# Two causal key tiles as one attention step, in a three-layer attention kernel with a new interleave

### Which function is being tuned?

```python
# B, S, SK, D, H = 4, 512, 77, 128, 16
x = layer0(x, ctx)          # cross attention (77 keys, mask), output rows, norm with scale and shift
for y in one block:
    x = x + attend(norm1(x), norm1(x), causal=True) @ sa_wo + sa_bo     # self attention, 512 keys
    x = x + attend(norm2(x), ctx, causal=False) @ ca_wo + ca_bo         # cross attention, 77 keys
    x = x + gelu(norm3(x) @ fc1_w + fc1_b) @ fc2_w + fc2_b

def attend(q, k, v, causal):           # after rotary turning of q and k
    s = einsum('blhd,bmhd->bhlm', q, k)
    if causal:
        s = where(tril, s, -inf)
    return einsum('bhlm,bmhd->blhd', softmax(s), v)
```

### Which lines change?

In SELF the third and fourth key tile (256 and 128 queries wide) become one step of 384 columns: one exponent instruction, one zeroing and one `pv` visit in place of two of each. The matmuls stay, one for each tile. `CUTS` now lists 24 places for one item in place of a pattern of 16: 12 of the 24 go to PE and 12 to POOL, where it was 8 and 24 of 32. The order is 753 steps, where it was 801, newly interleaved. Copies out of PSUM (`keep`, `turn_max`, `turn_out`, `turn_hat`) and normalisations (`post_norm`, `hat`) are handed to ACT or DVE by tables, item by item, and `WEIGHS` has 13 places on DVE and 19 on POOL, where it was 17 and 15. Semaphores are counted per engine for it.

```diff
-SELF_STEPS = [(b, i, kt) for b in range(2) for i in range(2) for kt in range(T)]
+SELF_STEPS = [(b, i, tiles) for b in range(2) for i in range(2) for tiles in ((0,), (1,), (2, 3))]
+DIAGONAL_STEP = 2 * P
...
+def width(tiles):
+
+    return sum(S - kt * P for kt in tiles)
...
+def segments(tiles):
+
+    return [(kt, at * DIAGONAL_STEP, S - kt * P) for at, kt in enumerate(tiles)]
...
+def diagonals(block, tiles):
+
+    if len(tiles) == 1:
+        return block[:, :, 0:P]
+    return block.rearrange("p j (s c) -> p j s c", c=DIAGONAL_STEP)[:, :, :, 0:P]
...
 WEIGHS = (
-    ("pool", "dve", "pool", "dve", "dve", "dve", "pool", "dve"),
-    ("dve", "pool", "pool", "dve", "pool", "dve", "dve", "dve"),
-    ("dve", "pool", "dve", "pool", "dve", "dve", "pool", "dve"),
-    ("dve", "pool", "dve", "pool", "pool", "pool", "pool", "pool"),
+    ("pool", "dve", "pool", "dve", "dve", "pool", "dve", "dve"),
+    ("pool", "pool", "pool", "dve", "dve", "dve", "pool", "pool"),
+    ("pool", "dve", "pool", "pool", "dve", "pool", "dve", "pool"),
+    ("pool", "dve", "pool", "pool", "dve", "pool", "pool", "pool"),
 )
...
 CUTS = (
-    "pe", "pe", "pool", "pool", "pool", "pool", "pool", "pool",
-    "pool", "pe", "pool", "pool", "pool", "pool", "pool", "pe",
+    "pe", "pe", "pe", "pool", "pool", "pe", "pool", "pool",
+    "pool", "pool", "pe", "pe", "pe", "pe", "pe", "pool",
+    "pool", "pe", "pool", "pool", "pe", "pool", "pool", "pe",
 )
...
+POSTS = ("dve", "dve", "act", "act")
+
+HATS = ("act", "act", "act", "dve", "act", "dve", "dve", "dve", "dve", "dve", "dve", "act")
...
+COPIES = {
+    "keep": ("act", "act", "act", "dve", "act", "act", "act", "act", "act", "act", "act", "act"),
+    "turn_max": ("dve", "act", "dve", "dve", "act", "act", "dve", "act", "act", "dve", "dve", "dve"),
+    "turn_out": ("dve", "act", "dve", "dve", "act", "act", "dve", "act", "act", "act", "act", "act"),
+    "turn_hat": ("act", "act", "act", "act", "act", "act", "act", "dve", "act", "act", "dve", "dve"),
+}
...
-                    cols = S - kt * P
+                    cols = width(STEPS[a][step][2])
                     act.activation(e[0:keys, place % 2, 2 * u:2 * u + 2, 0:cols], ps_e[0:keys, E_AT[at] % E_RING, :, 0:cols],
-                                   ACT.Exp).then_inc(e_done, 1)
+                                   ACT.Exp).then_inc(e_done["act"], 1)
...
+                if kind == "hat" and normaliser(kind, n) == "dve":
+                    normalised(n, a + 2).then_inc(normed["dve"], 1)
...
-                            ins = pe.matmul(dst, k_st[n % RING][:, h, kt * P:(kt + 1) * P], queries[:, h, kt * P:S],
-                                            start=True, stop=not by_pe)
+                            for kt, at_e, cols in segments(tiles):
+                                ins = pe.matmul(pair[:, jj, at_e:at_e + cols], k_st[n % RING][:, h, kt * P:(kt + 1) * P],
+                                                queries[:, h, kt * P:S], start=kt == tiles[0],
+                                                stop=not by_pe and kt == tiles[-1], skip_group_check=True)
                             if by_pe:
-                                ins = pe.matmul(dst[:, 0:P], ident16[:], causal_t[:], start=False, stop=True)
+                                cut = diagonals(pair[:, jj:jj + 1, :], tiles)
+                                mask_cols = causal_t[:].unsqueeze(1)
+                                if len(tiles) > 1:
+                                    mask_cols = mask_cols.unsqueeze(1).broadcast_to([P, 1, len(tiles), P])
+                                ins = pe.matmul(cut, ident16[:], mask_cols, start=False, stop=True, skip_group_check=True)
...
-                    for j in range(GROUP):
-                        at_v = (kt * H + head(bank, i, j)) * VW + skip
-                        cols = S - kt * P
-                        ins = pe.matmul(ps_o[32 * j:32 * j + 32, S - cols:S], v_st[n % RING][:, at_v:at_v + 32],
-                                        e[:, place % 2, j, 0:cols], start=first, stop=last, skip_group_check=True)
+                    for kt, at_e, cols in segments(tiles):
+                        for j in range(GROUP):
+                            at_v = (kt * H + head(bank, i, j)) * VW + skip
+                            ins = pe.matmul(ps_o[32 * j:32 * j + 32, S - cols:S], v_st[n % RING][:, at_v:at_v + 32],
+                                            e[:, place % 2, j, at_e:at_e + cols], start=first,
+                                            stop=last and kt == tiles[-1], skip_group_check=True)
```

More of the change, by code:

```diff
@@ L88, in head @@
     return b * (H // 2) + 2 * j + i
-CROSS_STEPS = [(b, i, 0) for b in range(2) for i in range(2)]
-SELF_STEPS = [(b, i, kt) for b in range(2) for i in range(2) for kt in range(T)]
+CROSS_STEPS = [(b, i, (0,)) for b in range(2) for i in range(2)]
+SELF_STEPS = [(b, i, tiles) for b in range(2) for i in range(2) for tiles in ((0,), (1,), (2, 3))]
[8 more added lines that the diff above has]
+    return block.rearrange("p j (s c) -> p j s c", c=DIAGONAL_STEP)[:, :, :, 0:P]
 STEPS = (CROSS_STEPS, SELF_STEPS, CROSS_STEPS)
@@ L175, in weigher, with normaliser, copier @@
     return WEIGHS[n][k]
+POSTS = ("dve", "dve", "act", "act")
+HATS = ("act", "act", "act", "dve", "act", "dve", "dve", "dve", "dve", "dve", "dve", "act")
+def normaliser(kind, n):
+    return POSTS[n] if kind == "post_norm" else HATS[n]
+COPIES = {
[4 more added lines that the diff above has]
+}
+def copier(kind, n):
+    return COPIES[kind][n] if kind in COPIES else "act"
 def turner(n):
@@ L195 @@
 TAKES = (
[L196 to L204, removed]
+    "ppppppppppMppMMpMMMMMMvMpMMMMpppMMMMMvMAMMMMpMpMMApAAAMAAApMMAAAAMMAMAMMMAAppAMcMAcApMcAAAcccMMAAAAA"
+    "pAccpAMMpAApMMMkpAAMAAMAcvMcMMcMpMApccMMcAAMAAcMAvAMMcApMMAMMMAMAMpMpMMkMMApMMMMvMMMcMAcMMcMApcMAMAM"
+    "AcMMAcMAMMAApMMAAAMMMMAMMMcMMAAcMMAMMMpMMMMMAMMcAMAMMAApAMMMMpMMMAcMMAMAcAMMAMAAvMMAcMAcAMpMMMAAMMMA"
+    "MMAAApAMMAAAcpAAAMAMMAAAcAMMAAAAcApkAAAAcAApAApAMAMMAMMAMAAMMMAAMMcAcMMpAMMAMAAMAMAMAMAMAMMcMAAMMMAM"
+    "AAMMAMMMMApMMAMvpMMMAAMMcMMMAAMAAvApAAcAAAAccAAAAMMAMAAMkMpMMpAMMMAAMAcMMpAMMpAMAAMMMMAAMMApMAMAAMMM"
+    "MAMAMMAMMMMAAMMMAAMMMcMMAMAMAMMAMAMApMMAvAAMMcMApAAAcAAAMcAAMpMAAAMpcAAAAApcMApAApAAMAAApMAAMAMAMpAM"
+    "MAMAAApAAMMAAMAvppAAAMcAMcAAAcMAAcAAMAcMApAMAMMcAMcMAcMpAMAAMAMAAApcMAAMMApcpAMApfAAvfMcAMMAMMAvcMAc"
+    "MAMMMMAAAMAcAMAAcAMAfAAfcAAAAAAcAAcAAAAAcAcAccfccfcff"
 )
@@ L325, in build @@
         v_full, v_out = sem("v_full"), sem("v_out")
-        e_full, e_done = sem("e_full"), sem("e_done")
+        e_full, e_done = sem("e_full"), {"act": sem("e_done_act"), "dve": sem("e_done_dve")}
         e_weighted = {"pool": sem("e_weighted_pool"), "dve": sem("e_weighted_dve")}
@@ L330, in build @@
         pv_done = sem("pv_done")
-        o_copied = sem("o_copied")
+        o_copied = {"act": sem("o_copied_act"), "dve": sem("o_copied_dve")}
         dve_done = sem("dve_done")
@@ L337, in build, with normed_by @@
         var_ready, rstd_ready = sems(B, "var_ready"), sems(B, "rstd_ready")
-        hat_ready = sem("hat_ready")
+        normed = {"act": sem("normed_act"), "dve": sem("normed_dve")}
         y_stored = sem("y_stored")
+        unit_copied, keep_copied, counted = [], [], {"act": 0, "dve": 0}
+        for kind, n, _ in ORDER:
+            for _ in range(E_UNITS.get(kind, 0)):
+                counted[copier(kind, n)] += 1
+                unit_copied.append((e_done[copier(kind, n)], counted[copier(kind, n)]))
+        counted = {"act": 0, "dve": 0}
+        for kind, n, _ in ORDER:
+            if kind == "keep":
+                counted[copier(kind, n)] += 1
+                keep_copied.append((o_copied[copier(kind, n)], counted[copier(kind, n)]))
+        def normed_by(engine, at):
+            kinds = ("post_norm", "hat") if engine == "act" else ("hat",)
+            return sum(kind in kinds and normaliser(kind, n) == engine for kind, n, _ in ORDER[:at + 1])
         def splits_before(at):
@@ L354, in rotations, with result_ready @@
             return sum(kind in ("q", "k", "kc") for kind, *_ in ORDER[:at + 1])
+        def result_ready(eng, n, k):
+            if k == 0 and n >= RING and (n - RING) // B == CROSS:
+                eng.wait_ge(v_full, V_AT[PLACE[("fc2", n - RING, 0)]] + 1)
+            eng.wait_ge(pv_done, pv_at(n, len(STEPS[n // B]) // 2 * (k + 1)))
         ROTATION = 3
@@ L365, in turn_and_split @@
                 eng.wait_ge(tab_in, 16)
-                eng.wait_ge(e_done, E_AT[at] + 1)
+                eng.wait_ge(*unit_copied[E_AT[at]])
                 for term in range(2):
@@ L457, in _ @@
                 if kind == "turn_max":
-                    sp.wait_ge(e_done, E_AT[at] + 1)
+                    sp.wait_ge(*unit_copied[E_AT[at]])
                     sp.dma_start(q_st[n % Q_RING][M_ROW:M_ROW + PARTS], m_tr[n % RING][:]).then_inc(m_stacked[n % RING], 16)
@@ L528, in _ @@
                     step, u = divmod(k, 2)
```

(94 more changed lines are left out.)

7 lines of the change are left out of this document (3 added, 4 removed).

### What did one profiled run look like?

The page is one execution under the profiler, slowest core; times in us unless marked ns, Lnnn a source line. Parts: engine busy times, 40 slices in busy tenths (PEclk is TensorE's granted clock), DMA queues, the critical chain, the costliest instruction groups (busy, mean ns, idle before and its releaser), DMA issues.

```text
span 445.9 us, 7831 instructions
## 1 busy us (share of the span) xinstructions
PE 364.5 (82%) x2864; PEld 189.7 (43%) x2864; DVE 283.4 (64%) x651; ACT 287.6 (65%) x427; POOL 202.6 (45%) x259
## 2 busy tenths in 40 slices
PE   4077988587777879998999979998889789988776
PEld 2044444152333444543445524554435345533554
DVE  3175888999789989972598428875246670730320
ACT  6882654564653446688857746668988888586452
POOL 8212645723869837482755343527531270110220
PEclk9996999898999989999999989999999999996999
DMA  6364522032021202101310121201202121000001
GB/s 196 110 203 122 191 97 73 7 106 91 27 92 50 72 4 71 39 2 47 123 49 2 47 65 44 70 17 46 68 16 90 40 82 42 29 4 1 24 1 48
DMA packets 36738, 27.97 MB, mean 63 GB/s; under 512 B 12495, under 2 KB 35727, under 8 KB 36444
## 3 DMA queue, kind: packets, MB, share of 16 engines
q1 hardware_dynamic: 36700, 27.47, 20.7%
HBM read 5.53 MB, written 1.05 MB: 15 GB/s over the span
## 4 chain that ended last, share of the span: by engine, by line
PE 40%; ACT 21%; DVE 17%; POOL 7%; issue 6%; DMA 5%; SPq 3%; ACTq 0%; DVEq 0%; POOLq 0%
PE ps_o L916 10%; ACT e L615 8%; PE ps_v L855 7%; PE ps_e L881 6%; DVE negm L742 5%; DVE e L715 4%; ACT rot L578 4%; SPq L429 3%; DMA q_flat<-m_tr 3%; PE ps_v L949 3%; PE ps_e L890 2%; PE ps_v L930 2%; PE ps_e L941 2%; PE ps_v L861 2%; ACT hat L627 2%
## 5 line engine op out<-in xcount | busy, mean ns | idle before, releaser
L615 ACT ACTIVATE e<-ps_e 77x1024 f32<-77x1024 f32 (+2 forms) x192 | 147.6, 805 | 67.6 <-PE ps_e L881 25.7
L742 DVE TENSOR_REDUCE negm<-ps_v 128x6 f32<-128x462 f32 (+5 forms) x272 | 154.6, 615 | 50.5 <-PE ps_v L855 27.3
L916 PE MATMUL ps_o<-e,v_st 128*32 128x512 f32 (+3 forms) x768 | 84.5, 513 | 5.8 <-DVE e L715 3.3
L855 PE MATMUL ps_v<-k_flat,q_flat 125*128 125x512 bf16 (+3 forms) x256 | 60.8, 309 | 10.3 <-DVE negm L742 5.9
L538 POOL TENSOR_SCALAR_AFFINE_SELECT e<-e 128x256 f32<-128x256 f32 x96 | 38.9, 413 | 46.8 <-ACT e L615 45.8
L881 PE MATMUL ps_e<-q_flat,k_flat 128*128 128x512 bf16 (+3 forms) x256 | 54.5, 302 | 4.7 <-ACT e L615 1.7
L505 POOL TENSOR_TENSOR rstd<-var,minus_half 128x4 f32<-128x4 f32 x16 | 19.2, 1200 | 69.9 <-DVE var L677 69.5
L531 POOL TENSOR_TENSOR e<-e,weight_t 77x1024 f32<-77x1024 f32 x15 | 37.3, 2494 | 27.5 <-ACT e L615 27.5
L368 POOL TENSOR_TENSOR rot<-rot,tab 128x512 f32<-128x512 f32 (+1 forms) x24 | 26.5, 1124 | 40.0 <-ACT rot L578 40.0
L861 PE MATMUL ps_v<-causal,ident 128*128 128x128 bf16 (+2 forms) x176 | 43.9, 250 | 0.0
L855 PEld LDWEIGHTS ps_v<-k_flat,q_flat 125*128 125x128 bf16 x256 | 22.8, 100 | 43.3 <-DVE negm L742 24.5
(11 more groups left out here) (117 smaller groups left out, 536.1 us busy)
## 6 DMA issues: line engine op xcount, KB each, us to landing
q_flat<-q SPq DMA_DIRECT2D x108, 128.0 KB
k_flat<-k SPq DMA_DIRECT2D x36, 128.0 KB
kc_flat<-kc SPq DMA_DIRECT2D x72, 19.2 KB
w<-in_weights SPq DMA_DIRECT2D x1, 1088.0 KB, 5.2
h_tr<-in_x_t SPq DMA_DIRECT2D x4, 256.0 KB, 3.2
resb<-in_x SPq DMA_DIRECT2D x4, 256.0 KB, 5.1
tab<-in_rope SPq DMA_DIRECT2D x1, 1024.0 KB, 7.8
out<-res SPq DMA_DIRECT2D x4, 256.0 KB, 2.3
```

The lines of the kernel that those rows point to most:

```text
L615: act.activation(e[0:keys, place % 2, 2 * u:2 * u + 2, 0:cols], ps_e[0:keys, E_AT[at] % E_RING, :, 0:cols], ACT.Exp).then_inc(e_done, 1)
L742: dve.tensor_reduce(negm[n % RING][:, t, h:h + heads], src[:, 0:heads * keys].rearrange("p (h k) -> p h k", h=heads), AX_X, ALU.max, negat ...
L855: ins = pe.matmul(dst[:, m * keys:(m + 1) * keys], queries[0:M_ROW, h + m, t * P:(t + 1) * P], rhs, start=(m == 0 and a != LAYER0), stop=( ...
L916: ins = pe.matmul(ps_o[32 * j:32 * j + 32, S - cols:S], v_st[n % RING][:, at_v:at_v + 32], e[:, place % 2, j, 0:cols], start=first, stop=l ...
```

### How fast was the old version?

| what | value |
|---|---|
| median of three runs | 448.67 us (448.66 to 449.08) |
| profiled execution: its time, its span | 447.64 us, 445.9 us |
| busy: PE, DVE, ACT, POOL | 364.5, 283.4, 287.6, 202.6 us |
| 200 to 240 us: PE, DVE, ACT, POOL busy | 37.17, 24.79, 29.31, 20.86 us |
| 360 to 400 us: PE, DVE, ACT, POOL busy | 36.20, 19.70, 31.89, 9.37 us |
| mask weighing, 77x1024: one on DVE (17 of them), one on POOL (15) | 1776 ns, 2494 ns |
| key tile copies of 128x512 on ACT: `o_un`, `h_tr` | 594 ns, 589 ns |

### What happened to the run time?

Slower: a run takes 2.1% more time than it did.

The changed kernel took 457.76 us (456.96 to 458.29) against 448.88 us beside it: a ratio of 1.0206, with a 95% interval of 1.0169 to 1.0244. It is slower by about 9 us. The profiled execution's span grew from 445.9 to 456.0 us.

A forecast was written before the change was run, and what follows sets the result against it. No single engine bounds the kernel: ScalarE -5, GpSimd -1, VectorE about 0 and TensorE +2.4 give -3.6 us, and refilled idle time -4. In sum -7.6 us, so 441 us, with 430 to 450 us 8 times in 10.

The forecast's parts named there:

- VectorE about 0: First layer's full stage: four weighings of 1.78 us and part of the norms leave VectorE, five to eight copies come; about 0.
- An order made anew fills idle time, another -4: Whole kernel: 48 fewer steps and a new order may fill part of TensorE's idle time, taken as -4 us.
- ScalarE 24 us x 0.21 = -5: Merged exponents, normalising and copies take some 24 us off ScalarE; times its 0.21 of the last-ending chain, -5 us.
- share of the chain: Each engine's part of the chain that ended last: TensorE 40%, ScalarE 21%, VectorE 17%, GpSimd 7% of the span.
- The -1 us for GpSimd: Zeroing on GpSimd falls from 38.9 us to at most 24.8 us of busy time, counted as -1 us.
- TensorE +6 x 0.40 = +2.4: Masking matmuls go from 64 to 96, perhaps +6 us pipelined; times TensorE's 0.40 of the last-ending chain, +2.4 us.
- the bound of 16: The most the added and wider masking matmuls could add to TensorE's busy time: +16 us.
- The rival that priced them at 454 us: TensorE limits from 160 us on, added masks count in full, relieved engines only idled: about 454 us; slower given 0.22.

### Why was the prediction wrong?

It said 441 us, 8 us faster, and the kernel became 9 us slower, 457.76 against 448.88 us. So it missed twice: the gains that it counted on did not come, and a loss that it had put at nothing did.

**The main cause.** The change re-sorts the first layer's steps and hands some of its weighings, copies and norms to other engines, and with that VectorE, which was the full engine there, waits more. From 60 us to the fourth item's last exponent VectorE was busy for 84.9 us before and 83.3 us after, but idle for 8.8 us before and 22.3 us after. With order and tables of the first layer alone put back, and all else of the change kept, the kernel took 449.77 us, a ratio of 1.0007 (0.9969 to 1.0046). The merge, the added masks and the later order lose nothing measurable, and gain nothing measurable either. That the order and the tables of the first layer together lose the time is shown by this; how they lose it is read from the traces. Each engine takes its steps in one fixed order. Where TensorE stands 6.3 us at the first item's normalised rows, the scores behind them cannot start, and VectorE stands up to 7.2 us at a turning that hangs on the same rows. The loss is spread: with only the start of the first layer put back (order up to the third item's exponents, tables of two items) it took 454.25 us, and with the first layer's old order but the new tables 462.93 us, though the wait of 7.2 us was gone there too. Which hand-overs behind the start cost the rest stays open.

**"VectorE about 0."** This is the step that failed. The prediction rightly called VectorE the full engine late in the first layer, 37.02 of 40 us, and then summed busy time only: four weighings fewer, some copies more, nothing in all. As a sum of work that was near, 1.6 us less; what it left out is idle time. On a full engine the price of a new order is the idle time that it lets in, here 13.5 us more of it in a stretch that became 11.9 us longer.

**"An order made anew fills idle time, another -4."** No row carried this. In the first layer it went the other way, and behind it nothing was filled: from the first exponent of the self attention to the last of all, both kernels take 249 us. In the first layer the old order with the new tables took 462.93 us and the new order with the old tables 465.6 us, both slower than the 448.88 us of the old pair: order and assignment have to be judged as a pair, and whether a pair is good could not be read from sums of busy time.

**"ScalarE 24 us x 0.21 = -5."** Most of the work did leave: ScalarE's busy time fell by 18.7 us, not by 24. But a share of the chain is no price for each microsecond taken from an engine. With the merge alone the kernel took 449.4 us, a ratio of 0.9999 (0.997 to 1.0029), while ScalarE lost 3.1 us and GpSimd 6.7 us in the self attention: there TensorE was busy for about 150 of 166 us, and the stretch stayed as long as it was. The -1 us for GpSimd also left out that the four weighings taken from VectorE come to it: its weighings grew from 37.3 to 47.3 us, and its busy time fell by 10.7 us in all.

**"TensorE +6 x 0.40 = +2.4."** Masking matmuls grew by 10.0 us of busy time, from 13.1 to 23.1 us: more than the 6 us taken, and within the bound of 16; TensorE's whole busy time rose by 1.2 us only. (That TensorE is busy 36 to 37 of 40 us from the self attention on was also too even: before, it was 33.8 to 38.0 us between 160 and 400 us.) The rival that priced them at 454 us pointed to the right side for a wrong reason: with them in place and the first layer as before, the time was 449.77 us.

**What the prediction left out: TensorE's clock.** Between 78 and 170 us the granted clock averaged 0.94 before and 0.85 after. The clock has two levels, 1.2 and 2.4 GHz, so 0.85 is 92 x 0.15 x 2 = 27.6 us at the lower one. Its longest fall came while TensorE stood still for 6.3 us: the clock was at the lower level from 81.5 to 91.7 us. With useless matmuls put into the idle places the mean rose to 0.98, and the kernel took 454.0 us, 3.8 us less than without them. The Trainium skill, "TensorE: Matmul & The Clock Gate", section "Terms", prices such time as the throttled time multiplied by the share of pulses withheld; by that, the 23.9 us at half speed that the useless matmuls took away would be worth an estimated 12 us. The runs here show 3.8 us, and at most 8.4 us by the ends of their intervals (1.0244 without and 1.0057 with the useless matmuls), and the measurement decides. A likely reason is that many of the slow matmuls ran where another engine was waited for; no run separates this.

### What carries over to other kernels?

A new global order is priced at the fullest engine of each stretch: look for what its next instruction will wait for, and for what stands behind that in the queue of the engine that feeds it. A sum of busy times moved between engines does not show this, and a share of the chain is no exchange rate for work taken away. When order and assignment were changed together, test the pair by stretches (old start, new rest), because putting back one half of the pair alone can be slower than either kernel.

### What did the runs show of the hardware?

TensorE's half-speed stretches between 78 and 170 us, 27.6 us in the changed kernel and 3.7 us with idle places filled (92 x 0.02 x 2), went with a difference of 3.8 us in the whole time. Filling an idle TensorE with matmuls whose result nobody reads made the kernel faster, 454.0 against 457.76 us, though it did 51 matmuls more.

Busy time is not always work: in the kernel before, the same weighing on VectorE took 1.21 us at 106.0 us, while GpSimd stood still, and 4.57 us at 81.1 us, where GpSimd was under way all the time.
